# Causal masks of the second attention moved from TensorE matmuls to VectorE's fused add and reduce, 256-column scores, and the retention constants loaded earlier

## The chip, the cores and the metric

One Trainium2 chip, 8 cores. Sixteen sequences of 256 tokens are split two to a core; every core runs the same program on its own sequences and they exchange nothing. The metric is the device time in microseconds of the slowest core. Engines: TensorE (PE in the profile), VectorE (DVE), ScalarE (ACT), GpSimd (POOL) and SyncE (SP), which here only issues DMAs.

## What is computed

Three blocks in a row on x of shape (16, 256, 128), in float32. In the kernel they are the "layers" FFN0, RET and FFN1.

```python
x = x + 0.5 * ffn(layernorm(x))      # FFN0
x = x + retention(layernorm(x))      # RET
x = x + 0.5 * ffn(layernorm(x))      # FFN1, the same weights as FFN0

def ffn(x):                          # 16 heads of 64, 31 routed experts, 3 active
    xn = rmsnorm(x, gamma1)
    q, k, v = rope(xn @ q_w + q_b), rope(xn @ k_w + k_b), xn @ v_w + v_b
    scores = q @ k.T / sqrt(64)
    scores = where(causal, scores, -inf)          # 256 x 256 per head and sequence
    attn_out = softmax(scores) @ v @ o_w + o_b + xn
    an = rmsnorm(attn_out, gamma2)
    ...                                           # router, shared expert, 31 experts
    return shared + routed + an + attn_out
```

The change touches how `scores` and `where(causal, ...)` are done in the two attentions, and when RET's constants are loaded.

## The kernel before

Everything is written out by hand: each engine has one queue of instructions in a fixed order, and the engines meet only at semaphores. `Signal.at(layer, n)` is the value that a semaphore has when step n of that layer is done.

**Attention of a layer.** It runs over UNITS = 16 units; a unit u is one pair of heads of one sequence (8 pairs, 2 sequences), so q and k of the pair fill the 128 partitions, 64 to a head. For a unit the engines do:

- PE `pair(u)`: q and k of the pair, six matmuls of 256 columns (L1059), three units ahead of its use, into one PSUM bank (`proj_ps`) that all pairs share. Before `pair(n)` PE waits until DVE has read the pair before it (`qk_read(layer, n - 1)`, semaphore qk_cos).
- DVE `rotate(u)`: four multiplications with sine and cosine (L1610); SP then swaps neighbouring partitions of one product by two DMAs (L452), and POOL `rotated(u)` subtracts it from the other (L646, semaphore qk_rot).
- PE `masks(u)` and `scores(u)`: the scores of head h lie in `S[u % 2][:, h, 0:384]`, as three blocks of 128 x 128: queries 0 to 127 against keys 0 to 127, then queries 128 to 255 against keys 0 to 127 and against keys 128 to 255. The first and the third lie on the diagonal. `masks` multiplies an identity with a triangle of -1e30 in bfloat16 into these two blocks of each head (L1113: one matmul of 256 columns for a head), and `scores` adds the products on top (L1122: six matmuls of 128 columns; float32 on TensorE gives two records for each, twelve in all, and those of the two heads lie in different halves of the array and run side by side).
- DVE: minus the row maximum of each block row, for both heads in one instruction (L1634: 256 elements to a partition; L1635: 512), semaphore mx.
- ACT `exponentials(u)`: four exponentials with the row sums as a second output (L836, an ACTIVATE and an ACTIVATION_READ_ACCUMULATOR each), semaphore p_exp.
- DVE: the reciprocal of the sums (L1629). POOL: four multiplications with it (L690). PE `turned(u)`: six transposes (L1136), three units later. ACT copies them (L820). PE `context(u)`: products with v (L1149, L1150). ACT adds the bias (L830).

The order in each queue, for step u of the loop:

- PE: `masks(u)` (waits for p_exp of unit u - 2, whose bank S it fills again), `turned(u - 3)`, `context(u - 4)`, `scores(u)` (waits for qk_rot), `pair(u + 3)`. After `scores(12)` the output projection of the first sequence (L1092, 16 matmuls) takes the place of a pair.
- DVE: reciprocal of u - 1 (waits for p_exp), maxima of u (waits for the scores), `rotate(u + 3)` (waits for the pair).
- ACT: copy of the transposes of u - 3, context of u - 4, exponentials of u.
- POOL: multiplications of u - 1, `rotated(u + 2)`; in FFN0 also a part of the weight preparation (L629).

**SP's queue around the end of FFN0's attention.** After the last swap (unit 15) it waits until all scores of FFN0 are done and then issues the six loads of RET's weights (`RETAINING`, 256 KB each, L599), then rcos, rsin and decay, RET's constants (`late`, 128 KB, 128 KB and 1 MB, L601), then `rows(FFN0)`: the gate table g of the first sequence is written to DRAM (`table_out`, L562, "gates<-V") and, when it has landed, read back spread over all partitions, two experts to a DMA (L580, "PT<-gates"). DVE multiplies the experts from number 10 on with these rows (L1749); for the nine before, TensorE spreads the gates. ACT issues the last pieces of the expert weights during the attention (`stream`, L460). RET waits for `s_late` first when it starts.

## Time and profile before

| | us |
|---|---|
| Three timed runs, median | 347.47 (346.41 to 349.91) |
| The profiled execution, its own time | 347.48 |
| Its span, slowest core (core 7) | 345.7 |
| Spans of the eight cores | 341.5 to 345.7 |

| engine | busy us of the span | share |
|---|---|---|
| PE | 314.7 | 91% |
| DVE | 277.5 | 80% |
| ACT | 252.8 | 73% |
| POOL | 195.0 | 56% |

The stages on core 7: FFN0's attention from about 16 to 90 us, its experts to about 160, RET to about 215, FFN1's attention to about 287, its experts to the end. The span goes from the first to the last instruction; the time of an execution is 1.8 us more (347.48 against 345.7). In the rows, `x12` is a count of records, and what stands in square brackets is how long the engine sat idle just before and what ended that.

### The profile page before, as it was taken

The page shows a single profiled execution, that of the slowest core. Times are in us where ns is not written, and L with a number is a line of the kernel's source. Part 1 is how long each engine was busy: PE and PEld are TensorE (multiplying, and loading weights), DVE is VectorE, ACT ScalarE, POOL GpSimd, SP SyncE. Part 2 cuts the span into 40 slices and gives each one's busy share as a digit, 9 for nine tenths or more (in the row PEclk, how much of TensorE's full clock was granted, in tenths as well). Part 3 has the DMA queues.
Part 4 walks back from the last instruction along what each step waited for, and adds up shares of the span by engine and source line. Part 5 has one row for each costly group of instructions (what it writes and reads, how often), then busy time and mean ns, then how long its engine had stood idle before and what let it go on. Part 6 is the DMA issues. An engine that isn't in the chain of part 4 may idle for free.

```text
span 345.7 us, 7673 instructions; the slowest of 8 cores (341.5 to 345.7 us)
## 1 busy us (share of the span) xinstructions
PE 314.7 (91%) x2568; PEld 273.0 (79%) x2568; DVE 277.5 (80%) x785; ACT 252.8 (73%) x722; POOL 195.0 (56%) x277
## 2 busy tenths in 40 slices
PE   8859999998986898988998898899999999989995
PEld 8648878786886788876787797678888778979994
DVE  3997999855678999996789757987874647999894
ACT  3867999869857697762755756777786787779992
POOL 2446799995473493045346744579899435342121
PEclk9987999999999899999999999999999999999999
DMA  6940533422947313422000000222121003802440
GB/s 145 257 140 31 166 112 105 135 67 62 280 100 202 87 49 111 111 73 62 0 2 3 0 3 0 75 79 90 64 91 36 31 2 72 236 33 65 141 152 16
DMA packets 19767, 30.12 MB, mean 87 GB/s; under 512 B 3088, under 2 KB 8208, under 8 KB 19600
## 3 DMA queue, kind: packets, MB, share of 16 engines
q1 hardware_dynamic: 17776, 27.08, 26.3%
q10 hardware_dynamic: 1952, 2.56, 2.8%
q8 instruction: 20, 0.33, 0.4%
q14 instruction: 19, 0.16, 0.1%
HBM read 22.15 MB, written 0.39 MB: 65 GB/s over the span
## 4 chain that ended last, share of the span: by engine, by line
PE 32%; DVE 21%; POOL 16%; issue 13%; ACT 9%; DMA 7%; SPq 1%; POOLq 0%; ACTq 0%; DVEq 0%
PE bank L1059 6%; POOL G L690 5%; PE scores L1122 4%; POOL E L646 4%; DVE gated L1757 4%; PE bank L1092 3%; PE transposes L1136 3%; PE bank L1149 3%; DVE V L1749 2%; DMA E<-E 2%; PE transposes L1059 2%; POOL E L649 2%; PE scores L1059 2%; POOL gated L715 2%; ACT G L836 2%
## 5 line engine op out<-in xcount | busy, mean ns | idle before, releaser
L690 POOL TENSOR_SCALAR G<-G,rinv 128x128 f32<-128x128 f32 (+1 forms) x128 | 55.4, 451 | 18.3 <-DVE rinv L1629 18.3
L836 ACT ACTIVATE G<-scores,negm 128x128 f32<-128x128 f32 (+1 forms) x128 | 52.1, 423 | 12.7 <-DVE negm L1635 12.5
L1757 DVE TENSOR_TENSOR gated<-V,gated 128x256 fp32r<-128x256 f32 x128 | 58.3, 459 | 2.1 <-POOL gated L715 2.1
L929 ACT ACTIVATE gated<-V 128x256 fp32r<-128x256 f32 x98 | 40.6, 414 | 19.7 <-DVE V L1749 14.7
L715 POOL TENSOR_SCALAR gated<-V 128x256 fp32r<-128x256 f32 x30 | 19.1, 638 | 61.3 <-DVE V L1749 44.5
L914 ACT ACTIVATE V<-scores,c_cols 128x256 f32<-128x256 f32 x86 | 39.4, 466 | 4.2 <-PE scores L1059 4.1
L646 POOL TENSOR_TENSOR E<-E 128x512 f32<-128x512 f32 x27 | 34.4, 1275 | 7.2 <-DMA E<-E 7.2
L1279 PE MATMUL transposes<-gated,hi_rew 128*128 128x256 f32 x124 | 34.7, 301 | 3.2 <-DVE gated L1757 3.1
L1279 PE MATMUL bank<-gated,hi_rew 128*128 128x256 f32 x124 | 33.1, 297 | 3.9 <-DVE gated L1757 3.4
L1122 PE MATMUL scores<-E 64*128 64x128 f32 x384 | 30.7, 294 | 4.9 <-POOL E L646 2.5
L1122 PEld LDWEIGHTS scores<-E 64*128 64x128 f32 x384 | 24.5, 191 | 11.3 <-issue 4.5
L820 ACT ACTIVATE PT<-transposes 128x768 f32<-128x768 f32 x32 | 26.2, 819 | 5.2 <-PE transposes L1136 5.2
L1279 PEld LDWEIGHTS bank<-gated,hi_rew 128*128 128x128 f32 x124 | 23.0, 188 | 7.2 <-DVE gated L1757 7.1
L1279 PEld LDWEIGHTS transposes<-gated,hi_rew 128*128 128x128 f32 x124 | 24.1, 194 | 4.8 <-DVE gated L1757 4.7
L1136 PE MATMUL transposes<-c_identf,G 128*128 128x128 f32 x192 | 26.6, 275 | 0.5 <-POOL G L690 0.4
L836 ACT ACTIVATION_READ_ACCUMULATOR G<-scores,negm 128x1 f32 x128 | 26.7, 208 | 0.0
L1610 DVE SCALAR_TENSOR_TENSOR E<-bank,qbh,CS 128x256 f32<-128x256 f32 x50 | 23.9, 479 | 3.1 <-PE bank L1059 3.1
L649 POOL TENSOR_TENSOR E<-E 128x512 f32<-128x512 f32 x7 | 14.3, 2041 | 20.0 <-DVE E L1622 12.5
L1059 PE MATMUL scores<-actH,hi_rew 128*128 128x256 f32 x84 | 24.3, 289 | 0.0
L1059 PE MATMUL scores<-actH,lo_rew 128*128 128x256 f32 x84 | 23.8, 283 | 0.0
L1610 DVE SCALAR_TENSOR_TENSOR E<-bank,c_cols,CS 128x256 f32<-128x256 f32 x50 | 23.8, 475 | 0.0
L1059 PE MATMUL scores<-actL,hi_rew 128*128 128x256 f32 x84 | 23.6, 281 | 0.0
(321 smaller groups left out, 1024.1 us busy)
## 6 DMA issues: line engine op xcount, KB each, us to landing
E<-E SPq DMA_DIRECT2D x54, 128.0 KB, 2.1
PT<-gates SPq DMA_DIRECT2D x23, 256.0 KB, 4.3
E<-gates SPq DMA_DIRECT2D x13, 256.0 KB, 6.3
c_rwo<-gates SPq DMA_DIRECT2D x8, 256.0 KB, 4.3
C<-in_rew SPq DMA_DIRECT2D x4, 256.0 KB, 5.1
C<-in_rew ACTq DMA_DIRECT2D x4, 256.0 KB, 3.4
c_decay<-in_decay SPq DMA_DIRECT2D x1, 1024.0 KB, 9.5
E<-in_rew ACTq DMA_DIRECT2D x3, 256.0 KB, 2.9
```

Source lines behind the costliest of these rows:

```text
L646: pool.tensor_tensor(dst, dst, swapped, ALU.subtract).then_inc(qk_rot.sem, 1)
L690: last = pool.tensor_scalar(w, w, rinv[:, n % NPB, q, h:h + 1], 1.0, ALU.mult, ALU.mult)
L820: act.activation(PT[:, n % 2, :, :], PT2[:, :, 0:SC], ACT.Copy).then_inc(pt_out.sem, 1)
L836: last = act.activation(prob[:, u % NPB, h, a:b], S[u % 2][:, h, a:b], ACT.Exp, bias=negm[:, u % 2, q, h:h + 1], accum_out=rsum[:, u % NPB ...
L914: act.activation(hsb[e % NH], h_ps(e), ACT.Gelu, bias=col("shb1") if k == 0 else col("reb1", k - 1)).then_inc(h_out.sem, 1)
L929: act.activation(gated_hi(e), hsb[e % NH], ACT.Copy).then_inc(hi_out_act.sem, 1)
L1059: last = pe.matmul(dst, w if tok is None else y, y if tok is None else w, start=k == 0, stop=k == 2)
L1122: last = pe.matmul(S[u % 2][:, h, at:at + P], qk[r, 0, q_at:q_at + P], qk[r, 1, k_at:k_at + P], start=False, stop=at == 2 * P)
L1136: last = pe.transpose(pt_ps[h][:, q * P:(q + 1) * P], w[:, q * P:(q + 1) * P], W["identf"][:, :])
L1279: last = pe.matmul(y_ps[g], weights[n][:, at:at + P], h, start=(k, j) == (0, 0), stop=(k, j) == (EXPERTS, 2))
L1610: last = dve.scalar_tensor_tensor(out=two(dst)[:, c, :], in0=ps[:, c, :], scalar=bias, in1=by[:, :], op0=ALU.add, op1=ALU.mult)
L1757: dve.tensor_tensor(gated_lo(e), hsb[e % NH], gated_hi(e).bitcast(F32), ALU.subtract)\
```

## The change

Four edits.

1. `scores` computes queries 128 to 255 against all 256 keys in one matmul of 256 columns for a head: four matmuls (eight records) in place of six (twelve).
2. In FFN0 the mask matmuls stay, but come behind the scores of their unit and close the accumulation; `masks` as a step of its own is gone, and its wait (now `bank_free`) stands ahead of `scores`, behind `turned` and `context`.
3. In FFN1 there is no mask matmul. DVE's two reductions become four `tensor_tensor_reduce` of 128, 256, 128 and 256 elements to a partition: each adds the mask (bfloat16, in SBUF) to the scores in PSUM, negates, writes the result back over the scores, and takes the minimum as accumulator. ACT's exponential reads them with scale -1. For this POOL writes zeros over the identity (128 x 128, bfloat16) during RET, so that the tile `masks` holds zeros and then the triangle.
4. SP issues RET's constants directly behind the last swap of FFN0's attention, ahead of the wait for FFN0's scores and of RET's weights.

```diff
-IN_BF16 = {"identb": (P, P), "maskneg": (P, P)}
+IN_BF16 = {"masks": (P, 2 * P)}
+FAR = 3.0e38
...
             for u in range(DMA_FROM[FFN0], UNITS):
                 swap_pairs(sp, FFN0, u)
+            for m in late:
+                sp.dma_start(W[m][:, :], ins[m]).then_inc(s_late, 16)
 
             sp.wait_ge(s_acc.sem, s_acc.at(FFN0, UNITS))
...
             for n, a, b in RETAINING:
                 sp.dma_start(raw_of((n, a, b)), ins[n][:, a:b]).then_inc(s_weight["ret"], 16)
-            for m in late:
-                sp.dma_start(W[m][:, :], ins[m]).then_inc(s_late, 16)
             rows(FFN0)
...
             def retention():
                 entered(RET)
+                pool.wait_ge(s_acc.sem, s_acc.at(FFN0, UNITS))
+                pool.memset(W["masks"][:, 0:P], 0.0).then_inc(s_ready, 1)
...
                         last = act.activation(prob[:, u % NPB, h, a:b], S[u % 2][:, h, a:b], ACT.Exp,
-                                              bias=negm[:, u % 2, q, h:h + 1], accum_out=rsum[:, u % NPB, q, h:h + 1])
+                                              bias=negm[:, u % 2, q, h:h + 1],
+                                              scale=-1.0 if layer == FFN1 else 1.0, accum_out=rsum[:, u % NPB, q, h:h + 1])
...
-            def masks(layer, u):
+            def bank_free(layer, u):
                 if u >= 2:
                     pe.wait_ge(p_exp.sem, p_exp.at(layer, u - 1))
...
-                for h in range(2):
-                    diagonal = S[u % 2][:, h, :].rearrange("p (a s) -> p a s", a=2)[:, :, 0:P]
-                    pe.matmul(diagonal, W["identb"][:, :], W["maskneg"][:, :].unsqueeze(1).broadcast_to((P, 2, P)),
-                              start=True, stop=False)
-
             def scores(layer, u):
                 pe.wait_ge(qk_rot.sem, qk_rot.at(layer, u + 1))
                 qk = two(qk_tile[u % QKS])
-                for q_at, k_at, at in ((0, 0, 0), (P, 0, P), (P, P, 2 * P)):
+                for q, (a, b) in enumerate(((0, P), (P, SC))):
                     for h in range(2):
                         r = slice(HD * h, HD * (h + 1))
-                        last = pe.matmul(S[u % 2][:, h, at:at + P], qk[r, 0, q_at:q_at + P], qk[r, 1, k_at:k_at + P],
-                                         start=False, stop=at == 2 * P)
+                        last = pe.matmul(S[u % 2][:, h, a:b], qk[r, 0, q * P:(q + 1) * P], qk[r, 1, 0:(q + 1) * P],
+                                         start=layer == FFN1 or q == 0, stop=layer == FFN1)
+                for h in range(2 if layer == FFN0 else 0):
+                    diagonal = S[u % 2][:, h, :].rearrange("p (a s) -> p a s", a=2)[:, :, 0:P]
+                    last = pe.matmul(diagonal, W["masks"][:, 0:P], W["masks"][:, P:2 * P].unsqueeze(1).broadcast_to((P, 2, P)),
+                                     start=False, stop=True)
                 last.then_inc(s_acc.sem, 1)
...
+            def masked_maxima(u):
+
+                for h in range(2):
+                    for q, (a, b) in enumerate(((0, P), (P, SC))):
+                        block = S[u % 2][:, h, a:b]
+                        last = dve.tensor_tensor_reduce(out=block, in0=block, in1=W["masks"][:, P - q * P:2 * P], scale=-1.0,
+                                                        scalar=FAR, op0=ALU.add, op1=ALU.min,
+                                                        accum_out=negm[:, u % 2, q, h:h + 1])
+                last.then_inc(mx.sem, 1)
```

PE's queue in FFN1, one unit in the middle of the attention, before:

```order
L1122 MATMUL scores<-E 128x128 [waits qk_rot]
L1122 MATMUL scores<-E 128x128 x5
L1059 MATMUL bank<-actH,hi_wq 128x256 [waits qk_cos]
...
L1059 MATMUL bank<-actL,hi_wk 128x256
L1113 MATMUL scores<-c_maskneg,c_identb 128x2x128 [waits p_exp]
L1113 MATMUL scores<-c_maskneg,c_identb 128x2x128
L1136 MATMUL transposes<-c_identf,G 128x128 [waits pt_out,p_norm]
```

and the same place after:

```order
L1121 MATMUL scores<-E 128x128 [waits qk_rot,p_exp]
L1121 MATMUL scores<-E 128x128
L1121 MATMUL scores<-E 128x256 x2
L1063 MATMUL bank<-actH,hi_wq 128x256 [waits qk_cos]
...
L1063 MATMUL bank<-actL,hi_wk 128x256
L1139 MATMUL transposes<-c_identf,G 128x128 [waits pt_out,p_norm]
```

The two mask matmuls between the pair and the transposes are gone, and the wait for p_exp stands at the scores.

DVE's queue in FFN1, one unit (rinv is the reciprocal, negm the negated maxima), before:

```order
L1629 RECIPROCAL rinv<-rsum 128x4 [waits p_exp]
L1634 TENSOR_REDUCE negm<-scores 128x2 [waits s_acc]
L1635 TENSOR_REDUCE negm<-scores 128x2
L1610 SCALAR_TENSOR_TENSOR E<-bank,qbh,CS 128x256 [waits qk_acc,s_swapped0]
L1610 SCALAR_TENSOR_TENSOR E<-bank,c_cols,CS 128x256
```

and after, where every `tensor_tensor_reduce` is two instructions, the operation and the read of its accumulator:

```order
L1641 RECIPROCAL rinv<-rsum 128x4 [waits p_exp]
L1632 ISA scores,negm<-scores,c_masks 128x128 [waits s_acc]
L1632 ISA negm 128x1
L1632 ISA scores,negm<-scores,c_masks 128x256
L1632 ISA negm 128x1
L1632 ISA scores,negm<-scores,c_masks 128x128
L1632 ISA negm 128x1
L1632 ISA scores,negm<-scores,c_masks 128x256
L1632 ISA negm 128x1
L1612 SCALAR_TENSOR_TENSOR E<-bank,qbh,CS 128x256 [waits qk_acc,s_swapped0]
```

Two instructions have become eight between the reciprocal and the rotation.

SP's queue behind FFN0's attention, before:

```order
L452 DMA E<-E 64x512
L599 DMA E<-in_rwq 128x512 [waits s_lo,s_acc]
L599 DMA E<-in_rwk 128x512
L599 DMA E<-in_rwv 128x512 x2
L599 DMA E<-in_rwg 128x512 x2
L601 DMA c_rcos<-in_rcos 128x256
L601 DMA c_rsin<-in_rsin 128x256
L601 DMA c_decay<-in_decay 128x2048
L562 DMA gates<-V 32x256 [waits gF_out]
```

and after:

```order
L453 DMA E<-E 64x512
L597 DMA c_rcos<-in_rcos 128x256
L597 DMA c_rsin<-in_rsin 128x256
L597 DMA c_decay<-in_decay 128x2048
L602 DMA E<-in_rwq 128x512 [waits s_lo,s_acc]
L602 DMA E<-in_rwk 128x512
L602 DMA E<-in_rwv 128x512 x2
L602 DMA E<-in_rwg 128x512 x2
L563 DMA gates<-V 32x256 [waits gF_out]
```

The three constants have moved from directly ahead of the gate table's write to ahead of the wait for the scores.

## Rows read from the trace of the kernel before

**Rows 1.** The page: span of the slowest core

```profile
span 345.7 us, 7673 instructions; the slowest of 8 cores (341.5 to 345.7 us)
```

**Rows 2.** Timeline, core 7, one steady unit of FFN1's attention: start us, us, engine, line

```profile
244.28 0.18 DVE L1629 RECIPROCAL rinv<-rsum 128x4 f32<-128x4 f32 x1 [0.18 <-ACT G L836]
...
244.95 0.42 DVE L1634 TENSOR_REDUCE negm<-scores 128x2 f32<-128x256 f32 x1 [0.49 <-PE scores L1122]
...
245.29 0.68 DVE L1635 TENSOR_REDUCE negm<-scores 128x2 f32<-128x512 f32 x1
...
245.66 0.39 PE L1113 MATMUL scores<-c_maskneg,c_identb 128*128 128x256 bf16 x2
...
245.88 0.82 PE L1136 MATMUL transposes<-c_identf,G 128*128 128x128 f32 x6
...
246.01 0.37 ACT L836 ACTIVATE G<-scores,negm 128x128 f32<-128x128 f32 x1 [0.69 <-DVE negm L1635]
...
246.27 0.19 ACT L836 ACTIVATION_READ_ACCUMULATOR G<-scores,negm 128x1 f32 x1
...
246.37 0.46 ACT L836 ACTIVATE G<-scores,negm 128x256 f32<-128x256 f32 x1
...
247.10 0.48 DVE L1610 SCALAR_TENSOR_TENSOR E<-bank,c_cols,CS 128x256 f32<-128x256 f32 x1
...
247.44 0.94 PE L1122 MATMUL scores<-E 64*128 64x128 f32 x12
...
247.76 0.18 DVE L1629 RECIPROCAL rinv<-rsum 128x4 f32<-128x4 f32 x1 [0.18 <-ACT G L836]
...
248.31 0.39 PE L1059 MATMUL bank<-actH,hi_wq 128*128 128x256 f32 x1
```

**Rows 3.** Timeline, FFN0's second unit: reciprocal and maxima with no wait between

```profile
26.12 0.17 DVE L1629 RECIPROCAL rinv<-rsum 128x4 f32<-128x4 f32 x1
26.21 0.39 DVE L1634 TENSOR_REDUCE negm<-scores 128x2 f32<-128x256 f32 x1
```

**Rows 4.** Timeline, DVE alone, FFN0's experts: operations that follow one another without a wait

```profile
96.06 0.41 DVE L1753 TENSOR_TENSOR V<-V,scores 128x256 f32<-128x256 f32 x1
96.39 0.41 DVE L1757 TENSOR_TENSOR gated<-V,gated 128x256 fp32r<-128x256 f32 x1
```

**Rows 5.** Timeline, FFN0's routing: the shortest operations of DVE

```profile
88.96 0.09 DVE L1709 MATCH_VALUE_LOAD rest<-E,aff 128x8 f32 x1
89.04 0.18 DVE L1709 MATCH_REPLACE8 rest<-E,aff 128x40 f32<-128x40 f32 x1
```

**Rows 6.** Chain that ended last, in order of time: a unit of RET

```profile
169.66 0.85 PE scores L1405 x8
```

**Rows 7.** Timeline, start of FFN1's attention: rotation of unit 3, and POOL behind its swap

```profile
222.29 0.47 DVE L1610 SCALAR_TENSOR_TENSOR E<-bank,qbh,CS 128x256 f32<-128x256 f32 x1
...
227.90 1.28 POOL L646 TENSOR_TENSOR E<-E 128x512 f32<-128x512 f32 x1 [2.15 <-DMA E<-E]
```

**Rows 8.** Timeline, end of FFN1's attention: the scores of unit 15

```profile
275.44 0.94 PE L1122 MATMUL scores<-E 64*128 64x128 f32 x12 [0.62 <-POOL E L646]
```

**Rows 9.** Timeline, end of FFN0's attention: the scores of unit 15

```profile
80.80 0.94 PE L1122 MATMUL scores<-E 64*128 64x128 f32 x12 [1.26 <-POOL E L646]
```

**Rows 10.** DMA issues from 60 to 115 us: median us to landing at the end

```profile
c_decay<-in_decay SPq DMA_DIRECT2D x1, 1024.0 KB, 9.5
```

**Rows 11.** Chain that ended last: FFN0's gate table and its rows

```profile
93.01 5.18 DMA gates<-V
98.20 5.94 DMA PT<-gates
```

**Rows 12.** Timeline, SP alone, FFN1: the same table write, and the first reads

```profile
287.65 0.33 SPq L562 DMA_DIRECT2D gates<-V  x1
289.17 1.28 SPq L580 DMA_DIRECT2D PT<-gates  x3
```

**Rows 13.** Timeline, DVE alone: the first expert of FFN0 gated from rows

```profile
104.16 0.43 DVE L1749 TENSOR_TENSOR V<-V,PT 128x256 f32<-128x256 f32 x1 [2.30 <-DMA PT<-gates]
```

More of the change, by code:

```diff
@@ L1633, in attention @@
                         dve.wait_ge(s_acc.sem, s_acc.at(layer, u + 1))
[L1634 to L1636 removed]
+                        if layer == FFN0:
+                            dve.tensor_reduce(negm[:, u % 2, 0, :], S[u % 2][:, :, 0:P], AX_X, ALU.max, negate=True)
+                            dve.tensor_reduce(negm[:, u % 2, 1, :], S[u % 2][:, :, P:SC], AX_X, ALU.max, negate=True)\
+                                .then_inc(mx.sem, 1)
+                        else:
+                            if u == 0:
+                                dve.wait_ge(s_ready, 4)
+                            masked_maxima(u)
                     for n in ([1, 2] if (layer, u) == (FFN0, 0) else []) + made_beside(u):
```

10 lines of the change are left out of this document (3 added, 7 removed).

## The prediction

> **What bounds the kernel now.** I read the stages of core 7, the slowest core (span 345.7 us, [rows 1]), one after another, since the four edits lie in different ones, and in each looked for the wait that ends last.
>
> *FFN1's attention, steady part.* The timeline of one unit [rows 2] shows a period of 3.48 us (reciprocal at 244.28, the next at 247.76). PE goes from one group of matmuls to the next almost without a gap, so it sets the pace. Close behind it is a loop through two engines, since DVE's queue has the reciprocal of unit u - 1 ahead of the maxima of unit u: exponentials, reciprocal, maxima, exponentials. How close: the maxima can follow the reciprocal after 0.09 us [rows 3], so at 244.37, and start at 244.95 because the scores come then. The loop has 0.58 us to spare and would run at 2.90 us. A second tie is PE's next pair, which needs the pair before it read by DVE: the rotation ends at 247.10 + 0.48 = 247.58, the pair starts at 248.31, 0.73 us to spare [rows 2].
>
> *FFN0's attention.* The scores of the last unit wait 1.26 us for POOL [rows 9], whose queue is longer there by the weight preparation. The end of this stage hangs on POOL, not on PE's matmuls.
>
> *FFN0's experts.* The chain that ended last goes through the write of the gate table, which takes 5.18 us to land, and the first read of its rows, 5.94 us [rows 11]; DVE then idles 2.30 us for them [rows 13]. In FFN1 the same write lands within 1.5 us (issued at 287.65, the reads behind it at 289.17, [rows 12]). What differs is the 1 MB of decay in the same queue just ahead, 9.5 us from issue to landing [rows 10].
>
> **The change, part by part.**
>
> *256-column scores.* RET already does this shape, two matmuls of 256 and two of 128 columns: 0.85 us [rows 6]. The six of 128 columns take 248.31 - 247.44 = 0.87 us [rows 2]. The columns are the same and the two heads run side by side either way: 0.02 us a unit.
>
> *Masks in FFN1, PE's side.* The two matmuls hold PE from 245.66 to 245.88, 0.22 us [rows 2]. PE's pace would fall to 3.48 - 0.22 - 0.02 = 3.24 us.
>
> *Masks in FFN1, DVE's side.* Now the maxima take M = 246.01 - 244.95 = 1.06 us from their start to ACT's. The new form has no row; I put it together. An operation on two tensors of 256 elements, one in PSUM, is followed by the next after 0.33 us [rows 4]. Between 256 and 512 elements a reduction grows from 0.42 to 0.68 us [rows 2], 1.0 ns an element, so 128 elements are worth 0.20 us. Four operations: 2 x (0.20 + 0.33) = 1.06 us. The four reads of the accumulator are the open price. ACT has such a read, and it puts 0.10 us between start and next start (246.27 to 246.37) and takes 0.19 us in full [rows 2]; DVE's shortest operation takes 0.08 us to the next [rows 5]. I take ACT's, as the same kind of instruction: 3 x 0.10, and for the last its 0.19 and 0.04 to the other engine. M' = 1.06 + 0.30 + 0.23 = 1.59 us, m = M' - M = 0.53 us more. The bounds: with reads at no cost M' is about 1.1 and m 0.1 or less; if every instruction waits for the full end of the one before, 2 x (0.28 + 0.41) + 4 x 0.19 + 0.04 = 2.18 and m = 1.1. Writing the result back to PSUM, which no row of DVE shows, is inside these bounds too: I take it at nothing, as the operation of [rows 4] writes its result at the rate of its reading.
>
> At this place a rule speaks against the change. The rows give 0.33 us for 256 elements with a source in PSUM. The Trainium skill, "VectorE: DVE Perf Modes", section "The TRN2 errata", has 120 cycles plus one for each element at 0.96 GHz for a source in PSUM, which is 0.26 us for 128 elements and 0.39 for 256. By it the four operations would be 1.30 us rather than 1.06, and the sum below 2.4 us worse; [rows 4] do not agree with it for operations in a row, and I keep them.
>
> *What that makes of FFN1's attention.* The loop becomes 2.90 + 0.53 = 3.43 us, above PE's 3.24: DVE and ACT set the pace, and most of PE's gain goes into waiting. By intervals between scores:
> - Start: the maxima of unit 0 lie ahead of the rotation of unit 3, whose swap POOL awaits at 227.90 [rows 7], and the scores of unit 3 behind that: + m = +0.53.
> - Units 3 to 4, PE alone, which has two transposes sets there: -0.24.
> - Units 4 to 12, eight intervals at the new loop: 8 x (3.43 - 3.48) = -0.40.
> - Units 12 to 13, PE's output projection, the loop has time to spare: -0.24.
> - Units 13 to 15: the scores of unit 15 wait for POOL [rows 8], which has worked off unit 13's exponentials first, and these wait for unit 13's maxima: +0.53.
> Sum +0.2 us; with m open, 10 m - 5.1 as long as m is over 0.34, and 2 m - 2.4 under that. The pair's 0.73 us to spare cover m = 0.53 and then are nearly gone (it waits only when the loop waits). POOL's writing of zeros during RET falls where POOL waits for DVE anyway; without that cover it would cost some 0.3 us.
>
> *Masks in FFN0.* The same two matmuls stand now behind the scores. With PE waiting for POOL they used to run in that wait; at unit 15 [rows 9] they now come between the scores and all that follows: +0.22 - 0.02 = +0.2 us. In the first units they fall into waits of PE for DVE and ACT. Nothing is gained in the middle, where POOL is the bound.
>
> *The constants earlier.* They stand directly behind the swap of unit 15, which has landed before the scores of that unit start at 80.80 [rows 9]; so they are issued before that and, at their 9.5 us [rows 10], landed before 90.3 at the latest. The table write at 93.01 [rows 11] finds only what is left of RET's weights ahead of it: landing after 1.5 to 2 us in place of 5.18, the rows some 3.3 us earlier, which is more than the 2.30 us of DVE's wait [rows 11 to 13]. Gain: 2.3 us, of which I see nothing late next: DVE is busy without a gap before and behind it. What the move passes: the last swap is ahead of it in the same queue; the last pieces of expert weights, which ACT's queue loads in that time, share the DMA engines with them and may land later. ACT asks for them a unit after their issue; I count nothing.
>
> **The sum.** -2.3 + 0.2 + 0.2 = -1.9 us. Against the profiled execution, whose own time is 347.48 us (1.8 us around the span, and as good as the median 347.47), that gives 345.6 us.
>
> **The rivals.**
> - *The reads of the accumulator are hidden.* For it: DVE starts the next operation ahead of the end of the one before (0.33 against 0.41 us, [rows 4]). Against it: ACT pays 0.10 for each. With m of 0.3 or less PE is the bound again: 2 x 0.3 - 2.4 = -1.8, in all -3.9, 343.6 us.
> - *The reads wait for half a drain or so*, m of 0.65 to 1.0. FFN1's attention then costs 1.4 to 4.9 us and eats the DMA's gain: 346.8 to 350.3, about 348.5 us. It decides at m = 0.72, where the whole change is worth nothing.
> - *Slower: the new operation of DVE holds the loop.* Place: between scores and exponentials of every unit of FFN1. Price: each instruction at its full duration, m = 1.1, 10 x 1.1 - 5.1 = +5.9, in all +3.8; or 768 elements at twice 1.0 ns, m = 0.53 + 0.77 = 1.3, +7.9, in all +5.8: 351.3 to 353.3 us, about 352.5. For it: the operation is of a kind that the trace does not have, and it writes to PSUM. Against it: every element-wise row of DVE moves about one element in 1.0 ns. The twofold time is a rule of the Trainium skill, "Vector Engine (DVE) Microarchitecture Reference", section "Points that are easy to get wrong": an operation of this family with two sources in SBUF that are not bfloat16 runs at half throughput, as no port is left for the accumulator. Here one source is in PSUM and the other is bfloat16, so by its letter it does not bite.
> - *The constants' move brings nothing*, since the rows' wait is replaced by another one or by the weights' traffic: 347.48 + 0.4 = 347.9 us. Against it: the table write of FFN1 shows the free price, 1.5 us.
>
> **How the numbers follow.** Chances: forecast (344 to 346.7) 0.38, hidden reads 0.22, half a drain 0.17, DVE holds the loop 0.13, no gain from the move 0.10. The predicted time is that of the likeliest, 345.6. One per cent, 3.5 us, is about what a measurement of this kernel can tell from no change. Faster by over 1% (under 344.0) is three quarters of the hidden reads and a fifth of the forecast: 0.24. Slower by over 1% (over 350.9) is the slow rival and the tail of the half drain: 0.15. The rest is 0.61. The range leaves out the slow rival and the lowest edge: 342.8 to 350.5 us.
>
> **What would show it.** In FFN1's attention: a period of 3.4 us, DVE's eight instructions taking about 1.6 us from start to ACT's start, the reciprocal followed by them without a gap, and PE idle ahead of the pair (waiting for DVE) by about 0.2 us a unit; a period of 3.24 speaks for hidden reads, one over 3.6 for the slow cases. In FFN0's experts: the table write landing in about 2 us, no wait of DVE for the rows. Last scores of FFN0: 0.2 us longer to what follows. The forecast is wrong above all where m is: each 0.1 us there is 1 us of the result.

## The result, and the profile after

The changed kernel takes 343.77 us (median of 5 runs, 343.58 to 351.8), the kernel before on the same chip 347.22: a ratio of 0.9893, 95% interval [0.9858, 0.9928]. Run twice more, on two chips, it gave 0.9878 [0.9858, 0.9898] and 0.9925 [0.9903, 0.9947]. So it is faster by 1.1, 1.2 and 0.75%, some 2.6 to 4.2 us, where 1.9 us were forecast. Disturbed executions are left out of all ratios, which is why a median and a ratio do not always match to the last digit.

The profiled execution took 343.58 us. Its slowest core is core 1, and unless another is named, the rows below are that core's. The page, beside [rows 1]:

```profile
span 341.8 us, 7480 instructions; the slowest of 8 cores (338.9 to 341.8 us)
...
PE 308.6 (90%) x2408; PEld 261.5 (77%) x2408; DVE 281.0 (82%) x881; ACT 252.4 (74%) x722; POOL 195.9 (57%) x278
```

**FFN1's attention, a steady unit.** The timeline of the changed kernel, which answers to [rows 2] (start us, us, engine, line):

```profile
240.80 0.93 PE L1121 MATMUL scores<-E 64*128 64x128 f32 x8
...
241.66 0.39 PE L1063 MATMUL bank<-actH,hi_wq 128*128 128x256 f32 x1
241.70 0.18 DVE L1641 RECIPROCAL rinv<-rsum 128x4 f32<-128x4 f32 x1 [0.27 <-ACT G L839]
...
241.79 0.28 DVE L1632 CUSTOM_DVE_ANT_0 scores<-scores,c_masks 128x128 f32<-128x128 f32 x1
...
241.99 0.14 DVE L1632 DVE_READ_ACCUMULATOR2_ANT negm<- 128x1 f32 x1
241.99 0.47 DVE L1632 CUSTOM_DVE_ANT_0 scores<-scores,c_masks 128x256 f32<-128x256 f32 x1
...
242.37 0.14 DVE L1632 DVE_READ_ACCUMULATOR2_ANT negm<- 128x1 f32 x1
242.37 0.33 DVE L1632 CUSTOM_DVE_ANT_0 scores<-scores,c_masks 128x128 f32<-128x128 f32 x1
...
242.62 0.14 DVE L1632 DVE_READ_ACCUMULATOR2_ANT negm<- 128x1 f32 x1
242.62 0.47 DVE L1632 CUSTOM_DVE_ANT_0 scores<-scores,c_masks 128x256 f32<-128x256 f32 x1
243.00 0.14 DVE L1632 DVE_READ_ACCUMULATOR2_ANT negm<- 128x1 f32 x1
243.00 0.48 DVE L1612 SCALAR_TENSOR_TENSOR E<-bank,qbh,CS 128x256 f32<-128x256 f32 x1
243.18 0.37 ACT L839 ACTIVATE G<-scores,negm 128x128 f32<-128x128 f32 x1 [0.45 <-DVE negm L1632]
...
244.09 0.93 PE L1121 MATMUL scores<-E 64*128 64x128 f32 x8
...
244.93 0.18 DVE L1641 RECIPROCAL rinv<-rsum 128x4 f32<-128x4 f32 x1 [0.27 <-ACT G L839]
```

Three things are to be read here. The four maxima take 243.18 - 241.79 = 1.39 us to ACT's start. That is 0.33 us more than the two reductions before. Each read of the accumulator starts at the same instant as the next operation (241.99, 242.37, 242.62, 243.00), so it takes no time of its own in the row. And the maxima follow the reciprocal after 0.09 us with no wait named (in the next unit after 0.14); before, they waited for the scores. The slack of the loop through DVE and ACT is gone. These rows alone don't tell which of the two holds the pace, as the maxima also start 0.99 us behind the start of the scores (240.80), just as they did before (248.43 behind 247.44); the experiments below do. From scores to scores it is 3.29 us here, 3.23 and 3.29 in turn, 3.26 in the mean; before it was 3.47.

**FFN0's gate table.** SP's timeline of the changed kernel, beside [rows 11, 12] (SPq is the issue of a transfer):

```profile
74.30 0.57 SPq L597 DMA_DIRECT2D c_rcos<-in_rcos  x1
74.92 0.45 SPq L597 DMA_DIRECT2D c_rsin<-in_rsin  x1
...
92.24 0.34 SPq L563 DMA_DIRECT2D gates<-V  x1
93.77 1.28 SPq L581 DMA_DIRECT2D PT<-gates  x3
```

The reads wait for the write's landing and start 1.53 us behind its issue, where [rows 11] had 5.18. DVE gates the first expert from rows without a wait, the row that answers to [rows 13] (timeline, DVE alone):

```profile
100.47 0.62 DVE L1774 TENSOR_TENSOR gated<-V,gated 128x256 fp32r<-128x256 f32 x1
101.01 0.41 DVE L1766 TENSOR_TENSOR V<-V,PT 128x256 f32<-128x256 f32 x1
```

This holds on all eight cores. Before, the wait was there on seven of them (1.17 to 2.69 us; none on core 2), 1.6 us in the mean. That mean is of one execution: in the profiles of the three kernels below that also load the constants late, the wait is 0.9, 1.0 and 1.4 us in the mean, and 0 to 3.06 us on a single core.

**What it gave back, first: the weights beside the constants.** ACT's timeline of the changed kernel:

```profile
81.63 0.63 ACT L798 ACTIVATE hi_rew<-E 128x512 fp32r<-128x512 f32 x1 [2.23 <-DMA E<-in_rew]
```

The landing times in the list of DMA issues from 60 to 115 us (KB each, median us to landing), beside [rows 10]:

```profile
c_decay<-in_decay SPq DMA_DIRECT2D x1, 1024.0 KB, 8.8
...
E<-in_rew ACTq DMA_DIRECT2D x2, 256.0 KB, 5.3
```

A piece of expert weights that ACT fetches in the same time lands after 5.3 us. On the same core of the kernel before these two took 3.4, and ACT waited for them on no core. Cores 3, 5 and 6 of the changed kernel wait too: 1.74, 1.64 and 1.36 us.

**What it gave back, second: TensorE's clock.** At the start of FFN1's attention five of the eight cores now have a stretch at the lower clock, which no core had there before. PE's timeline of core 1 shows it and what stands ahead of it:

```profile
217.98 0.49 PE L1069 MATMUL bank<-c_identf,N 128*128 128x128 f32 x2 [1.57 <-DVE N L1541]
218.40 0.93 PE L1121 MATMUL scores<-E 64*128 64x128 f32 x8
...
220.34 0.63 PE L1063 MATMUL transposes<-hi_wv,actL 128*128 128x512 f32 x1
220.77 0.63 PE L1063 MATMUL bank<-hi_wv,actH 128*128 128x512 f32 x1
...
224.77 0.40 PE L1063 MATMUL transposes<-lo_wv,actH 128*128 128x512 f32 x1
225.00 0.39 PE L1063 MATMUL transposes<-hi_wv,actL 128*128 128x512 f32 x1
```

Matmuls of 512 columns follow one another after 0.43 us (220.34 to 220.77) at 1.2 GHz, and after 0.23 us (224.77 to 225.00) at 2.4. In the kernel before the same place reads (PE's timeline, core 7):

```profile
220.85 0.50 PE L1065 MATMUL bank<-c_identf,N 128*128 128x128 f32 x2 [1.33 <-DVE N L1539]
```

PE's wait is 0.24 us longer in the changed kernel, on all eight cores (1.57 to 1.59 us against 1.32 to 1.35).

**Stage by stage.** Times read from the timelines, each a mean over the eight cores of the profiled execution, in us. "FFN1 attention" goes from the scores of its unit 0 to its table write, "units 4 to 12" is the steady part inside it.

| kernel | start to scores of FFN0 unit 3 | to unit 15 | to table write | to first row-gated expert | to FFN1 attention | FFN1 attention | units 4 to 12 | to the end |
|---|---|---|---|---|---|---|---|---|
| before | 31.8 | 48.2 | 12.2 | 10.4 | 113.7 | 69.9 | 27.8 | 57.8 |
| changed | 30.8 | 48.2 | 12.7 | 8.8 | 113.6 | 68.5 | 26.1 | 58.0 |

The sum goes from 344.1 to 340.6, -3.5 us: -1.4 in FFN1's attention, -1.6 behind the table write, -1.0 in FFN0's first units, +0.5 at the end of FFN0's attention. These are two single executions, and the one of the kernel before is a long one: its cores' mean of 344.1 us is 0.7 to 1.2 above that kernel's mean on three chips (342.9 to 343.4), the changed kernel's 340.6 lies within that kernel's own 340.4 to 340.8. So what the rows' wait and the first units gave, which vary from one execution to another, is likely smaller than it stands here. Units 4 to 12 of FFN1 agree to 0.03 us over the cores of a kernel.

### The profile page after: what moved, and what is told of

Its sections match the earlier page's. It is cut to its first block, busy times and chain, and to the rows that moved or that the text cites. A ratio compares the mean times of both kernels' runs of the same rounds, so it can differ in the third digit from the quotient of the medians.

```text
span 341.8 us, 7480 instructions; the slowest of 8 cores (338.9 to 341.8 us)
## 1 busy us (share of the span) xinstructions
PE 308.6 (90%) x2408; PEld 261.5 (77%) x2408; DVE 281.0 (82%) x881; ACT 252.4 (74%) x722; POOL 195.9 (57%) x278
## 4 chain that ended last, share of the span: by engine, by line
PE 38%; DVE 30%; POOL 10%; ACT 10%; issue 6%; DMA 4%; SPq 0%; ACTq 0%; DVEq 0%; POOLq 0%
DVE gated L1774 6%; PE bank L1063 6%; PE scores L1063 4%; PE bank L1281 4%; PE bank L1096 4%; POOL G L691 3%; PE scores L1121 3%; PE transposes L1063 3%; DVE V L1766 3%; POOL E L647 3%; PE bank L1152 3%; PE transposes L1139 3%; ACT G L839 2%; DVE E L1612 2%; DMA E<-in_rew 2%
## 5 line engine op out<-in xcount | busy, mean ns | idle before, releaser
L839 ACT ACTIVATE G<-scores,negm 128x128 f32<-128x128 f32 (+1 forms) x128 | 52.1, 424 | 12.2 <-DVE negm L1632 7.4
L1121 PE MATMUL scores<-E 64*128 64x128 f32 (+1 forms) x256 | 29.8, 350 | 6.3 <-POOL E L647 3.2
L1121 PEld LDWEIGHTS scores<-E 64*128 64x128 f32 x256 | 17.0, 187 | 12.3 <-issue 7.7
```

The costliest lines, as they stand in the source:

```text
L839: last = act.activation(prob[:, u % NPB, h, a:b], S[u % 2][:, h, a:b], ACT.Exp, bias=negm[:, u % 2, q, h:h + 1], scale=-1.0 if layer == FF ...
L1121: last = pe.matmul(S[u % 2][:, h, a:b], qk[r, 0, q * P:(q + 1) * P], qk[r, 1, 0:(q + 1) * P], start=layer == FFN1 or q == 0, stop=layer == ...
```

## The experiments

Each ran beside the kernel before on the same chip. "Mean of cores" is the mean span of the eight cores, over the same executions that the ratio is taken from. It moves less from one execution to the next (a standard deviation of 0.1 to 0.5 us) than the slowest core (0.4 to 1.4), and as a kernel's mean it is uncertain by 0.05 to 0.2 us. It was 343.2 us for the kernel before on the first chip, 343.4 on the second and 342.9 on the third. For the changed kernel it was 340.8 in the result above and about 340.5 on the second and third chip. All ratios but that of the one more reduction lie clear of 1, and none is 2% away from it.

**One part of the change at a time** (first chip).

*The constants alone*, the kernel before with SP's order of the changed one:

```
             for u in range(DMA_FROM[FFN0], UNITS):
                 swap_pairs(sp, FFN0, u)
+            for m in late:
+                sp.dma_start(W[m][:, :], ins[m]).then_inc(s_late, 16)
             sp.wait_ge(s_acc.sem, s_acc.at(FFN0, UNITS))
...
-            for m in late:
-                sp.dma_start(W[m][:, :], ins[m]).then_inc(s_late, 16)
```

> The kernel before with one edit: RET's constants ahead of the wait for FFN0's scores. Theory (the move is worth the DVE's wait for the rows, 1.6 us as a mean over the cores, less what ACT then waits for the last expert weights, 0.5 us): 1.1 us faster than before, no idle time of DVE ahead of the first gated row, the table write landing in 1.5 us, ACT idle up to 2 us ahead of one weight piece on some cores. Rival (the whole gain of the changed kernel comes from VectorE's masks): within 0.5 us of before.

Measured: 346.0 us, ratio 0.9971 [0.9945, 0.9996], mean of cores -0.9. From table write to first row-gated expert it took 8.8 us in place of 10.4, as in the changed kernel. The wait is gone. The gain of 0.9 us is less than the 1.6 us of wait in the profiled execution of the kernel before; with the 0.9 to 1.4 us that kernels with late constants show elsewhere, less ACT's new wait (0.3 us in the mean here), it fits.

*The two PE edits*, masks behind 256-column scores in both attentions, DVE unchanged:

```
                 for u in range(UNITS + LAG):
-                    if u < UNITS:
-                        masks(layer, u)
...
             def scores(layer, u):
...
-                for q_at, k_at, at in ((0, 0, 0), (P, 0, P), (P, P, 2 * P)):
+                for q, (a, b) in enumerate(((0, P), (P, SC))):
...
+                for h in range(2):
+                    diagonal = S[u % 2][:, h, :].rearrange("p (a s) -> p a s", a=2)[:, :, 0:P]
+                    last = pe.matmul(diagonal, W["identb"][:, :], W["maskneg"][:, :].unsqueeze(1).broadcast_to((P, 2, P)),
+                                     start=False, stop=True)
```

> The kernel before with the TensorE edits alone: 256-column scores, and the masks behind the scores in both attentions. Theory (the same columns and the same masks, so the pace of FFN1 stays 3.46 us a unit; what FFN0 gained up to its unit 15, 1.0 us as a mean over the cores, comes from this order): 0.5 to 1.0 us faster. Rival (that 1.0 us is chance, where the clock falls in the first units): FFN0's unit 15 starts as before at 80.0, and the added 0.2 us behind its scores make it 0.2 us slower.

Measured: 345.54 us, ratio 0.9959 [0.9943, 0.9974], mean of cores -1.5, more than the 0.5 to 1.0 expected. I had not foreseen it: the period is 3.36 us where 3.47 less 0.02 was due. Its timeline of PE in FFN1, core 1:

```profile
241.92 0.93 PE L1118 MATMUL scores<-E 64*128 64x128 f32 x8
242.78 0.39 PE L1122 MATMUL scores<-c_maskneg,c_identb 128*128 128x256 bf16 x2
242.93 0.37 PE L1059 MATMUL bank<-actH,hi_wq 128*128 128x256 f32 x1
243.13 0.28 PE L1059 MATMUL bank<-actH,lo_wq 128*128 128x256 f32 x1
```

and the same matmul of the kernel before (core 7), whose scores start at 247.44 [rows 2]:

```profile
248.53 0.28 PE L1059 MATMUL bank<-actH,lo_wq 128*128 128x256 f32 x1
```

From the scores' start to the second matmul of the pair it is 1.21 us. In the kernel before, without masks in between, it is 1.09. So two matmuls of 256 columns cost 0.12 us there. Ahead of the transposes they cost 0.22. The last experiment below tells the order from the width.

*The masked maxima alone* in FFN1, scores of 128 columns, FFN0's masks ahead, constants late:

```
-                for h in range(2):
+                for h in range(2 if layer == FFN0 else 0):
                     diagonal = S[u % 2][:, h, :].rearrange("p (a s) -> p a s", a=2)[:, :, 0:P]
...
+                        else:
+                            if u == 0:
+                                dve.wait_ge(s_ready, 4)
+                            masked_maxima(u)
```

> The kernel before with VectorE's masks in FFN1 alone (masks ahead of the scores in FFN0, scores of 128 columns, constants loaded late). Theory (the maxima take 1.40 us, 0.34 more than before, reads of the accumulator take no time of their own; PE at 3.26 us): FFN1's attention 1.4 us shorter, the whole 1.4 us faster, steady period 3.24 to 3.28 us. Rival (the pace came from the 256-column scores): period near 3.46.

Measured: 345.68 us, ratio 0.9962 [0.9948, 0.9976], mean of cores -1.6; period 3.27 us, FFN1's attention 68.5 us; the lower clock on four cores.

*The constants directly behind the output weights*, all else as in the changed kernel:

```
             sp.dma_start(W["ow"][:, :], ins["ow"]).then_inc(s_ow, 16)
+            for m in late:
+                sp.dma_start(W[m][:, :], ins[m]).then_inc(s_late, 16)
             for u in range(DMA_FROM[FFN0], UNITS):
```

> The changed kernel with RET's constants loaded still earlier, directly behind ow, ahead of all swaps of FFN0. Theory (ACT's wait for the last expert weights, up to 2.2 us and 0.5 us as a mean, comes from sharing the DMA engines with decay): that wait is gone, 0.5 us faster than the changed kernel, 343.2. Rival (1.25 MB more in the queue delays the first swaps of FFN0 or the pieces that ACT loads from 32 us on): 1 to 3 us slower than the changed kernel, 345 to 347.

Measured: 344.09 us, ratio 0.9913 [0.9882, 0.9945], mean of cores 340.6 against 340.8 of the changed kernel. ACT waits for expert weights on no core, and these land after 3.0 to 4.0 us (3.5 to 5.3 in the changed kernel). But seven cores had the lower clock at the start of FFN1's attention, and the gain is inside the uncertainty; the 0.5 us that was expected did not show. By the mean of cores the parts add up to -0.9 - 1.5 - 1.6 = -4.0, the whole is -2.4 to -2.9: the second and third both shorten FFN1's attention (by 0.8 and 1.4 us) and can't do so twice. That accounts for some 0.8 us; the rest, up to 0.8, isn't settled.

**What sets FFN1's period** (second chip).

> The changed kernel, nothing altered, to have it beside the next three on one chip. It should come out at 343.8 us again, within 0.5, some 3.4 under the kernel before, and show on half of its cores or more the half clock at 218 to 221 us, at the start of the second FFN's attention.

Measured: 343.4 us, ratio 0.9878 [0.9858, 0.9898]; the lower clock on four cores.

*No mask in FFN1*, the plain reductions there:

```
-                        if layer == FFN0:
+                        if True:
                             dve.tensor_reduce(negm[:, u % 2, 0, :], S[u % 2][:, :, 0:P], AX_X, ALU.max, negate=True)
```

> The changed kernel with no causal mask in the second FFN's attention at all (it is left out of what is computed): the two plain reductions of the first attention in place of the four masked maxima, as cheap as in the kernel before (1.06 us in place of 1.39). It shows what TensorE alone allows once the masks are out of its queue. Theory A (as forecast: TensorE's own work sets 3.24, the maxima's chain is within 0.03 of it): period of FFN1's units 3.22 to 3.26, units 4 to 12 in 25.9 to 26.1 us against 26.1 of the changed kernel; the start and the end of the attention each give back about 0.3 us, so 0.5 to 0.8 us under the changed kernel in all. Rival (VectorE holds the changed kernel's loop and TensorE could go faster): period 3.1 or less, and 1.5 us or more under the changed kernel.

Measured: 343.1 us, ratio 0.9861 [0.9838, 0.9885], mean of cores -1.0 against the changed kernel. By the medians it is only 0.3 us, so its size rests on the mean of cores and on FFN1's attention, 66.9 against 68.1 us on the cores without the lower clock. Units 4 to 12 take 25.8 us, a period of 3.23. Its timeline of DVE (core 0) shows slack ahead of the maxima again:

```profile
244.25 0.18 DVE L1641 RECIPROCAL rinv<-rsum 128x4 f32<-128x4 f32 x1 [0.18 <-ACT G L839]
244.67 0.42 DVE L1647 TENSOR_REDUCE negm<-scores 128x2 f32<-128x256 f32 x1 [0.24 <-PE scores L1121]
245.01 0.68 DVE L1648 TENSOR_REDUCE negm<-scores 128x2 f32<-128x512 f32 x1
...
247.48 0.18 DVE L1641 RECIPROCAL rinv<-rsum 128x4 f32<-128x4 f32 x1 [0.19 <-ACT G L839]
```

The maxima wait for PE's scores, and PE's own pace is 3.23 us. The loop of the changed kernel needs 2.90 + 0.33 = 3.23 us too, and the two together run at 3.26; which wait makes the last 0.03 isn't shown. DVE's price of the mask is then about 0.3 us in the middle, 0.3 at the end (units 13 to 15: 7.9 against 8.2 us) and 0.5 at the start (units 0 to 4: 14.9 against 15.5 us, on the cores without the lower clock).

*One more reduction* ahead of the masked maxima:

```
+                dve.tensor_reduce(spare[:, 0:1], S[u % 2][:, 0, P:SC], AX_X, ALU.max, negate=True)
                 for h in range(2):
                     for q, (a, b) in enumerate(((0, P), (P, SC))):
```

> The changed kernel with one more VectorE reduction over 256 columns (0.33 us from rows 4) ahead of each unit's masked maxima in FFN1, its result thrown away: the maxima then take 1.72 us, what a dearer form of them would have cost. If the loop through VectorE (2.90 us plus the surplus over 1.06) now sets the period, as in the forecast's step (c), it goes from 3.26 to 2.90 + 0.66 = 3.56, units 4 to 12 take 28.5 us in place of 26.1, and the whole comes to +10 x 0.33 less what is hidden: 2.4 to 3.3 us over the changed kernel, no better than the kernel before. Rival: the extra operation fits into VectorE's idle time (17% of the span): period under 3.35 and less than 1 us over the changed kernel.

Measured: 348.75 us, ratio 1.0016 [0.999, 1.0041], mean of cores +3.7 against the changed kernel. Its timeline of DVE, core 0:

```profile
240.91 0.18 DVE L1643 RECIPROCAL rinv<-rsum 128x4 f32<-128x4 f32 x1 [0.27 <-ACT G L840]
241.01 0.39 DVE L1629 TENSOR_REDUCE spare<-scores 128x1 f32<-128x256 f32 x1
241.32 0.28 DVE L1634 CUSTOM_DVE_ANT_0 scores<-scores,c_masks 128x128 f32<-128x128 f32 x1
...
244.46 0.18 DVE L1643 RECIPROCAL rinv<-rsum 128x4 f32<-128x4 f32 x1 [0.27 <-ACT G L840]
```

The operation holds DVE for 0.31 us (241.01 to 241.32), and the period goes from 3.26 to 3.55, nearly all of it, to what the loop needs: 2.90 + 0.33 + 0.31 = 3.54. There is no slack left in the loop, though DVE is busy for only 82% of the changed kernel's span. 0.31 us a unit costs 3.7 us in all, more than the 2.4 to 3.3 expected: 2.3 in units 4 to 12, 1.0 ahead of them and 0.4 behind. The whole gain of the change is gone.

**The lower clock at the start of FFN1's attention** (second chip).

*Ten unread matmuls* in PE's wait there:

```
                         pe.wait_ge(*qk_read(layer, 1))
+                        if layer == FFN1:
+                            fill(10)
                         transposed(layer, 0, 1)
```

> The changed kernel with ten matmuls of 256 columns, whose result nobody reads, put into TensorE's idle time ahead of the second transposition of FFN1's unit 0 (1.57 us idle at 217.98 on core 1). Theory A: the half clock at 218 to 221 us follows from that idle time (it comes behind it on five cores of eight), and costs 0.7 us where it comes. Then it is gone on all cores, the start of unit 0 to that of unit 3 takes 15.4 us on each instead of 16.1 on some, and the time falls by 0.3 to 0.7 us against the changed kernel. Rival: the half clock comes from what happened earlier, and the fillers only delay the transposition; then it still stands on half of the cores, and the time is the same or up to 0.3 us worse.

Measured: 342.61 us, ratio 0.9857 [0.9834, 0.988], mean of cores 340.16 against 340.45. The windows of core 4, first of the changed kernel beside it (us, busy time and instructions of PE, PEld, DVE, ACT and POOL, granted clock, DMA share, GB/s):

```profile
216.00:218.00 2.00, 0.43 (x4) 0.25 (x2) 2.00 (x8) 0.53 (x2) 1.10 (x2) 1.00 0.10 39
218.00:220.00 2.00, 1.52 (x11) 1.03 (x11) 2.00 (x11) 1.32 (x6) 0.60 (x1) 0.76 0.25 92
220.00:222.00 2.00, 2.00 (x6) 1.52 (x6) 2.00 (x11) 1.47 (x6) 1.47 (x3) 0.50 0.18 66
```

Then of the kernel with the fillers:

```profile
216.00:218.00 2.00, 1.70 (x14) 1.27 (x12) 2.00 (x7) 0.34 (x2) 1.01 (x1) 1.00 0.17 65
218.00:220.00 2.00, 1.52 (x12) 1.07 (x12) 2.00 (x10) 1.51 (x6) 0.79 (x1) 1.00 0.18 67
220.00:222.00 2.00, 2.00 (x13) 1.45 (x13) 2.00 (x11) 1.66 (x6) 1.48 (x4) 1.00 0.26 95
```

With PE busy for 1.70 of the two microseconds ahead, in place of 0.43, the clock stays at 2.4 GHz, here and on all eight cores. Unit 0 to unit 3 takes 10.8 us on every core (the 15.4 and 16.1 us of the expectation are those of unit 0 to unit 4). In the changed kernel it is 10.8 to 10.9 us on the cores without the lower clock and 11.7 to 12.2 on the others, of which 0.3 or more is made up by unit 4, so that 0.5 to 1.0 us of FFN1's attention is what the lower clock costs a core. FFN1's attention is 68.1 us, 1.8 under the kernel before. In the mean of cores the gain is 0.3 us with an uncertainty of 0.1; the two ratios overlap.

The lower clock goes with the length of this wait over the 14 profiled executions, of eight cores each. Where it is 1.32 to 1.35 us (the kernel before and that with the constants alone), none of 16 cores has the stretch; where it is 1.43 to 1.47 us (masks behind the scores, in the two kernels that keep them in FFN1), one of 16; where it is 1.57 to 1.61 us (no mask matmuls in FFN1), 30 of 56; where it is filled, none of 24. So the masks' matmuls that left PE's queue made the wait longer, and with the longer wait the lower clock became frequent. But the same 1.57 us left 26 cores at 2.4 GHz, so the wait's length alone does not decide it.

**The best version, and the order of the masks** (third chip).

> The changed kernel once more, as the measure for the next two on the same chip: 343.6 us, within 0.5.

Measured: 344.31 us, 0.2 above the expected span, ratio 0.9925 [0.9903, 0.9947]; the lower clock at the start of FFN1's attention on four cores.

*Fillers in FFN0 as well*, sixteen ahead of unit 1's scores:

```
                         bank_free(layer, u)
+                        if layer == FFN0 and u == 1:
+                            for _ in range(16):
+                                pe.matmul(S[1][:, 0, 0:2 * P], HI["rwg"][:, 0:P], HI["rwg"][:, 0:2 * P], start=True, stop=True)
                         scores(layer, u)
```

> The changed kernel with the ten unread matmuls in FFN1's unit 0 (as before, where they took the half clock away on all eight cores) and sixteen more in FFN0, into the idle time of 2.49 us ahead of unit 1's scores (23.06 on core 1), behind which a half clock stands at about 24 us on six cores of eight. If it follows from that idle time too, it goes, and the start of unit 3 comes 0.3 to 0.8 us earlier on those cores; FFN0's first units also wait for expert weights and for rotated tiles, so that it may reach the end only in part: 0.2 to 0.6 us under the kernel with the fillers in FFN1 alone. If those units wait for other engines in any case, nothing changes at the end.

Measured: 343.13 us, ratio 0.9882 [0.9858, 0.9906], mean of cores 339.73 against 340.54 of the changed kernel. The lower clock at 24 us, on six cores of the changed kernel beside it, is gone on all eight. Unit 3's scores start at 30.1 us in place of 30.9, and to unit 15 it takes 48.6 us in place of 48.2: half of it is lost again, between units 3 and 4. That stretch takes 5.3 us on all eight cores, with PE's pair waiting 0.85 us for DVE; on the six cores that had the lower clock it was 4.8 us, with a wait of 0.3.

*These fillers and the constants first*, the kernel above with:

```
             sp.dma_start(W["ow"][:, :], ins["ow"]).then_inc(s_ow, 16)
+            for m in late:
+                sp.dma_start(W[m][:, :], ins[m]).then_inc(s_late, 16)
```

> Both sets of fillers and the retention constants directly behind the output weights, where ScalarE's wait of up to 2.2 us for its last expert weights did not show. The best version that the runs so far point to: 342.3 us, 0.3 under the kernel with fillers alone if the removed wait reaches the end on the slowest core, and the same as that kernel if it does not (the kernel with the constants first and without fillers measured 344.1, no better than the changed kernel, but had the half clock at 218 us on seven cores).

Measured: 342.41 us, ratio 0.9866 [0.9844, 0.9888], mean of cores 339.44: by it 1.1 us under the changed kernel on the same chip, and 3.5 under the kernel before. ACT waits for expert weights on no core (on five in the run before this one). It has the lowest time of the study, though the ratio of the kernel with ten fillers alone (0.9857, on another chip) can't be told from its own.

*The order alone*, the kernel before with the masks' matmuls behind six scores of 128 columns:

```
-                                         start=False, stop=at == 2 * P)
+                                         start=at == 0, stop=False)
+                for h in range(2):
+                    diagonal = S[u % 2][:, h, :].rearrange("p (a s) -> p a s", a=2)[:, :, 0:P]
+                    last = pe.matmul(diagonal, W["identb"][:, :], W["maskneg"][:, :].unsqueeze(1).broadcast_to((P, 2, P)),
+                                     start=False, stop=True)
```

> The kernel before with the masks' matmuls behind the scores in both attentions, the scores still six of 128 columns for each unit. It parts the two edits that together took the period from 3.47 to 3.36. Theory A: the gain is the order's alone, since the masks' matmuls (128 rows) then fill the 0.11 us that TensorE otherwise loses between the scores (64 rows) and the next matmul of 128 rows; period 3.37 to 3.39, units 4 to 12 in 27.0 to 27.1 us, and 0.9 to 1.5 us under the kernel before. Rival: it is the wider scores that make it short; then the period stays at 3.45 or more, and the time at the kernel before's.

Measured: 346.15 us, ratio 0.9975 [0.996, 0.999], mean of cores -0.7, a little less than the 0.9 to 1.5 expected; units 4 to 12 take the 27.0 us of theory A. Its timeline of PE in FFN1, core 0:

```profile
242.09 0.94 PE L1118 MATMUL scores<-E 64*128 64x128 f32 x12
242.96 0.39 PE L1122 MATMUL scores<-c_maskneg,c_identb 128*128 128x256 bf16 x2
243.10 0.37 PE L1059 MATMUL bank<-actH,hi_wq 128*128 128x256 f32 x1
243.30 0.28 PE L1059 MATMUL bank<-actH,lo_wq 128*128 128x256 f32 x1
...
245.46 0.94 PE L1118 MATMUL scores<-E 64*128 64x128 f32 x12
```

The period is 3.37 us. So 0.10 us a unit comes from the order and some 0.01 from the wider scores. 256-column scores with the masks still ahead of them weren't run.

## Why the forecast's range held, and which of its steps were off

The forecast was 345.6 us, -1.9; the measurement is 343.77, some 3.5 under. It lies in the range, but just outside the forecast's own part of it (344 to 346.7) and beside the rival of hidden reads (343.6). In FFN1 it is the rival that happened: m is 0.33, the period 3.26 and not 3.4, and PE does not stand idle for 0.2 us more ahead of the pair, which starts 0.86 us behind the scores as before (0.87).

*256-column scores, 0.02 us a unit:* right. With the order taken out, 0.01 is left (3.37 to 3.36).

*PE's own pace of 3.24 without masks:* right, 3.23 in the run without any mask.

*DVE's maxima, m = 0.53:* this is the term that was mis-sized; it measured 0.33. The sum had 2 x (0.20 + 0.33) for the operations, 0.10 for each of three reads and 0.23 for the last. Both halves were off, in opposite ways. The reads take no slot, since each starts with the next operation: 0.14 us for the last and 0.04 to ACT are all that shows. The operations are dearer: 0.20 to 0.25 us from start to start for 128 elements and 0.38 for 256, 1.21 us for the four in place of 1.06. ScalarE's read was the wrong row to lean on: a similar instruction, but on another engine. What makes the operations dearer, the write back to PSUM or something else, isn't shown.

For 256 elements the measured 0.38 us is beside the 0.39 of the Trainium skill, "VectorE: DVE Perf Modes", section "The TRN2 errata", which I had set aside for the 0.33 of [rows 4]. For 128 elements it would have 0.26, where the rows have 0.20 and 0.25. An estimate from its prices, with 0.18 us for the last read, puts the maxima at 1.48 us, 0.09 above the measured 1.39; the forecast's 1.59 was 0.20 above.

The rival of half throughput from the Trainium skill, "Vector Engine (DVE) Microarchitecture Reference", section "Points that are easy to get wrong", did not come. 256 elements at twice 1.0 ns each would have been over 0.5 us, and the row has 0.47 in full and 0.38 to the next.

*The loop of 2.90 us + m:* right in its slope. At m = 0.33 it says 3.23, measured 3.26; with 0.31 us more of DVE's time it went to 3.55. The formula 2m - 2.4 gives -1.7 for FFN1's attention at the measured m, and the run without the lower clock shows 68.1 - 69.9 = -1.8. The forecast's +0.2 was the formula at the wrong m. That the sum then fits to 0.1 us is partly luck. Interval by interval, that run against the kernel before, with the formula at m = 0.33 and then the forecast in brackets: units 0 to 4, -0.3 (+0.1; +0.29); 4 to 12, -1.7 (-1.9; -0.40); 12 to 13, -0.2 (-0.2; -0.24); 13 to 15, +0.4 (+0.3; +0.53). At the start the formula is 0.4 too high, as PE's side was priced too low there: without any mask units 0 to 4 take 14.9 us where the kernel before has 15.8, a gain of 0.9 where 0.24 was put down, and DVE's masks take 0.5 of it back. In the middle and at the end it is 0.35 too low together. At the end the scores of unit 15 still wait for POOL, longer than in [rows 8] (PE's timeline of the changed kernel):

```profile
271.45 0.93 PE L1121 MATMUL scores<-E 64*128 64x128 f32 x8 [1.51 <-POOL E L647]
```

The changed kernel itself has -1.4, as it pays about 0.4 in the mean for a lower clock that I had not looked for: PE's wait for DVE at 218 us is 1.57 us, 0.24 longer than before, about the 0.22 us of the masks' matmuls that are gone from its queue. That the lower clock hangs on this wait is shown by the fillers; why it comes on some cores and not on others with the same wait isn't settled.

*Masks behind the scores in FFN0, +0.2:* of the right sign and about half the size at the end (with the two PE edits alone, unit 15 to table write took 12.35 us in place of 12.23). "Nothing is gained in the middle, where POOL is the bound" was wrong as a mechanism: behind the scores the masks cost 0.12 us in place of 0.22 where PE sets the pace, and PE sets it in FFN0's units 7 to 10 as well, where the period fell from 3.47 to 3.36 us. For the total from unit 3 to unit 15 it came out right (48.2 us both times), since these tenths are mostly lost again between units 3 and 4 and between 10 and 12. FFN0's first units ended 0.3 to 1.1 us earlier in all other kernels (the fillers there aside), the one with constants alone among them, so most of that is not shown to come from the change.

*The constants, -2.3:* the mechanism was right, the table write lands after 1.5 us and DVE's wait is gone. The size was read from the one core with 2.30 us of wait, and the mean over the cores is 1.6, in one execution, and 0.9 to 1.4 in others. "I count nothing" for the expert weights beside them was wrong: ACT waits up to 2.2 us on four cores. The constants alone gave 0.9 us at the end. With the constants first, and the fillers on both sides of the comparison, the wait is gone and 0.3 us comes back (339.73 to 339.44, uncertain by 0.15).

So the sum -2.3 + 0.2 + 0.2 reads, as measured by stages, -1.6 (constants), +0.5 (end of FFN0's attention, with ACT's wait in it), -1.4 (FFN1), and -1.0 in stages I had at nothing: the first units -1.0, RET's -0.2 and the end's +0.2. The forecast's 345.6 us is thus too high by 1.6 us in FFN1 and by 1.0 in the stages at nothing, and too low by 0.7 and 0.3 in the other two: the range held with errors of both signs in it.

## What to carry to other kernels

When work is moved from the engine that sets the pace to another, find the loop that the second engine is part of and its slack, not its busy share, and take the slack against the pace that the first engine will have. Here the loop had 0.58 us to spare at PE's old pace and 0.34 at its new one; 0.33 us used that up and cost 1.0 us over the whole attention, and the next 0.31 cost 3.7 us. Read a wait on all cores, and in more than one execution, before pricing its end: here core 7 had 2.30 us where the mean was 1.6 and, in other executions, 0.9 to 1.4. And when a transfer is moved out of one engine's way, list what shares the DMA engines in the new place, with who waits for it.

## What the runs showed of the hardware

- VectorE's read of the accumulator behind a fused operation (0.14 us) runs beside the next operation and takes no slot. ScalarE's takes 0.09 to 0.10 us of its queue.
- The fused maximum from PSUM to PSUM with a bfloat16 mask takes 0.38 us from start to start for 256 elements and 0.20 to 0.25 for 128.
- After scores of 64 rows TensorE spends 0.22 us on the next matmul of 256 columns with 128 rows, and 0.12 on those that follow. Two bfloat16 matmuls of 256 columns between cost 0.12 us together; elsewhere 0.22. What the engine does in that time wasn't tested.
- Ten unread matmuls in a wait of 1.57 us kept TensorE at 2.4 GHz on all eight cores where four or five fell to 1.2 without them, and sixteen in a wait of 2.49 us did the same at another place. Over 14 profiled executions, the fall to 1.2 GHz came behind the first of these waits on none of 16 cores where it was 1.32 to 1.35 us, on one of 16 at 1.43 to 1.47, and on 30 of 56 at 1.57 to 1.61.
- A table write of 32 KB behind a 1 MB load in the same queue landed after 5.2 us, and after 1.5 without that load just ahead; a 256 KB load in another queue beside that 1 MB took 5.3 us in place of 3.4.
